# Delta rule on one Trainium2 core: where the read-back is issued, where beta is spread, and the layout of the output norms

## The diff under test

The layout ends with the four stores. Of the 64 transfers of the read-back SP issues 32 in the scores (after waiting for the stores) and 16 in the inversion, ahead of its stores of zeros; ACT issues the last 16 in the inversion, after its copies. POOL's products of beta and the diagonal move into the projection; they are kept, for all 16 tiles, in parts of `mkv` that are not in use yet (`spare`), and PE takes all of them at the start of the layout. In the output stage, the sum of squares is taken with tokens on partitions: root and reciprocal then work on 128 x 64 numbers a batch, ACT copies the result out to all channels of a head, and PE transposes it back into PSUM, where DVE reads it. All four batches are unrolled.

```diff
 phase_delta_project:
+        @block.gpsimd
+        def _(pool):
+            def diagonal(n, k):
+                pool.wait_ge(b_out, n + 3)
+                pool.tensor_tensor(spare(n), beta[:, ds(n, 1), :].rearrange("p o h -> p (o h)").unsqueeze(2)
+                                   .to_broadcast([P, H, C]),
+                                   st.c("eye16").unsqueeze(1).to_broadcast([P, H, C]), ALU.mult).then_inc(bx_ok, 1)
+            pipeline(pool, NT, 2, (0, diagonal))
 phase_delta_layout, PE:
-            pe.sem_inc(bt_ps, 2)
+            for n in range(NT):
+                b, tb = divmod(n, TB)
+                for hg in range(HG):
+                    last = pe.matmul(p_b[:, b * HG + hg, tb * CT:(tb + 1) * CT], spare(n)[:, hg * HP:(hg + 1) * HP, :],
+                                     st.c("heads"), start=True, stop=True)
+            last.then_inc(bt_ps, 1)
             with pe.Fori(0, TB) as tb:
...
-                    pe.wait_ge(bx_ok, n + 1)
-                    for hg in range(HG):
-                        last = pe.matmul(p_b[:, b * HG + hg, ds(tb * CT, CT)], bx[:, u, hg * HP:(hg + 1) * HP, :],
-                                         st.c("heads"), start=True, stop=True)
-                    last.then_inc(bt_ps, 1)
 POOL:
-                    pool.wait_ge(bt_ps, n + 1)
-                    pool.tensor_tensor(bx[:, u], beta[:, ds(t, 1), :]...
 SP:
-            sp.wait_ge(st_d, 16 * TB)
-            back = kvb_dram.rearrange("(b c j) (g h) w -> h j c b g w", b=B, j=C, g=HG)
-            for h in range(HP):
...
-                        sp.dma_start(mkv[h * C:(h + 1) * C, :, b * HG + hg, C:C + KVW],
-                                     back[h, :, :, b, hg, :]).then_inc(mkv_ld, 16)
+def read_back(eng, kvb_dram, mkv, mkv_ld, heads):
+    rows = kvb_dram.rearrange("(b c j) (g h) w -> h j c b g w", b=B, j=C, g=HG)
+    for h in heads:
+        for b in range(B):
+            for hg in range(HG):
+                eng.dma_start(mkv[h * C:(h + 1) * C, :, b * HG + hg, C:C + KVW],
+                              rows[h, :, :, b, hg, :]).then_inc(mkv_ld, 16)
 phase_delta_scores:
+        @block.sync
+        def _(sp):
+            sp.wait_ge(stored, 16 * TB)
+            read_back(sp, kvb_dram, mkv, mkv_ld, range(HP // 2))
 phase_delta_invert, SP first, ACT last:
+            read_back(sp, kvb_dram, mkv, mkv_ld, range(HP // 2, 3 * HP // 4))
...
+            read_back(act, kvb_dram, mkv, mkv_ld, range(3 * HP // 4, HP))
 phase_delta_out, ACT:
             def take_root(b, u):
-                for g in range(HG):
...
-                    act.activation(r[:, u, g, :], p_ms[g][:, :], ACT.Sqrt, bias=eps[:, :]).then_inc(root, 1)
+                act.wait_ge(ms_ps, b + 1)
...
+                act.activation(r[:, u % 2], p_ms[:, :, :], ACT.Sqrt, bias=eps[:, :],
+                               scale=DH ** -0.5).then_inc(root, 1)
+            def widen(b, u):
+                act.wait_ge(rec, b + 1)
+                for g in range(HG):
+                    act.activation(rx[:, u % 2, g], r[:, u % 2, :, g * HP:(g + 1) * HP].unsqueeze(3)
+                                   .to_broadcast([P, TB, HP, DH]), ACT.Copy).then_inc(wide, 1)
...
-            pipeline(act, B, 2, (0, square), (0, take_root), (1, take_y))
+            pipeline(act, B, B, (0, square), (1, take_root), (1, widen), (2, take_y))
 DVE:
+            def invert(b, u):
+                dve.wait_ge(root, b + 1)
+                dve.reciprocal(r[:, u % 2], r[:, u % 2]).then_inc(rec, 1)
             def normalise(b, u):
                 for g in range(HG):
-                    dve.reciprocal(r[:, u, g, :], r[:, u, g, :]).then_inc(rec, 1)
...
-                    dve.scalar_tensor_tensor(on[:, u, g, :], outputs(b, g), onw.tile[:, 0:1], r[:, u, g, :],
+                    dve.scalar_tensor_tensor(on[:, u % 2, g, :], outputs(b, g), onw.tile[:, 0:1], p_r[g][:, :],
                                              ALU.mult, ALU.mult).then_inc(on_ok, 1)
...
-            pipeline(dve, B, 2, (0, normalise), (1, take_stats))
+            pipeline(dve, B, B, (1, invert), (1, normalise), (2, take_stats))
 PE:
-                    pe.matmul(p_ms[g][:, :], st.c("mean_blk"), sq[:, u, g, :], start=True, stop=True).then_inc(ms_ps, 1)
+                for t in range(TB):
+                    for g in range(HG):
+                        last = pe.matmul(p_ms[:, t, g * HP:(g + 1) * HP], sq[:, u % 2, g, t * P:(t + 1) * P],
+                                         st.c("heads"), start=True, stop=True)
+                last.then_inc(ms_ps, 1)
+            def over_heads(b, u):
...
+                for g in range(HG):
+                    pe.wait_ge(wide, HG * b + g + 1)
+                    for t in range(TB):
+                        last = pe.matmul(p_r[g][:, t * P:(t + 1) * P], rx[:, u % 2, g, t, :, :],
+                                         st.c("ident"), start=True, stop=True)
+                    last.then_inc(r_ps, 1)
...
-            pipeline(pe, B, 2, (0, mean_squares), (1, project))
+            pipeline(pe, B, B, (0, mean_squares), (1, over_heads), (1, project))
```

More of the change, by code:

```diff
@@ L272, in _, with phase_delta_project @@
             dve.wait_ge(agg, NT)
-def phase_delta_project(nc, st, wall, qr, kvb, beta, norms, zeros):
+def phase_delta_project(nc, st, wall, qr, kvb, beta, norms, zeros, spare):
     W = 3 * D + H
@@ L282, in phase_delta_project @@
         eps, root, rstd = sem("eps"), sem("root"), sem("rstd")
+        bx_ok = sem("bx")
         xn_ok, xt_ps, xt_ok, proj = sem("xn"), sem("xt_ps"), sem("xt"), sem("proj")
@@ L364, in _, with phase_delta_layout @@
             pipeline(act, NT, 2, (0, take_xt), (1, take))
-def phase_delta_layout(nc, st, qr, kvb, beta, norms, kqt, kvb_dram, mkv, rates, mkv_ld):
+def phase_delta_layout(nc, st, qr, kvb, beta, norms, kqt, kvb_dram, rates, spare, stored):
     with ExitStack() as ctx:
@@ L372, in phase_delta_layout @@
         lim, root, rec, scal = sem("lim"), sem("root"), sem("rec"), sem("scal")
-        n_ok, t_ps, k_back, st_d = (sem(n) for n in ("n", "t_ps", "k_back", "st"))
+        n_ok, t_ps, k_back = (sem(n) for n in ("n", "t_ps", "k_back"))
         taken = [sem("taken_act"), sem("taken_dve")]
-        bx_ok, bt_ps, rate_ok = sem("bx"), sem("bt_ps"), sem("rate")
+        bt_ps, rate_ok = sem("bt_ps"), sem("rate")
         kq = sb("kq", [P, 2, 2, D])
-        bx = sb("bx", [P, 2, H, C])
         p_b = ps("p_b", [P, G, NC_])
@@ L449, in _ @@
                     take(act, tb, b, 0)
-            act.wait_ge(bt_ps, NT + 2)
+            act.wait_ge(bt_ps, 1)
             for k, sign in enumerate((1.0, -1.0)):
@@ L460, in _ @@
                     n, u, t = tb * B + b, b % 2, tb + b * TB
-                    pool.wait_ge(bt_ps, n + 1)
-                    pool.tensor_tensor(bx[:, u], beta[:, ds(t, 1), :].rearrange("p o h -> p (o h)").unsqueeze(2)
-                                       .to_broadcast([P, H, C]),
-                                       st.c("eye16").unsqueeze(1).to_broadcast([P, H, C]), ALU.mult).then_inc(bx_ok, 1)
                     pool.wait_ge(n_ok, 2 * n + 1)
@@ L474, in _ @@
                              kvb[:, :, :, :].rearrange("p (b t) h w -> p b t (h w)", b=B)[:, :, tb, :]
-                             ).then_inc(st_d, 16)
-            sp.wait_ge(st_d, 16 * TB)
-            back = kvb_dram.rearrange("(b c j) (g h) w -> h j c b g w", b=B, j=C, g=HG)
-            for h in range(HP):
-                for b in range(B):
-                    for hg in range(HG):
-                        sp.dma_start(mkv[h * C:(h + 1) * C, :, b * HG + hg, C:C + KVW],
-                                     back[h, :, :, b, hg, :]).then_inc(mkv_ld, 16)
+                             ).then_inc(stored, 16)
+def read_back(eng, kvb_dram, mkv, mkv_ld, heads):
[5 more added lines that the diff above has]
+                              rows[h, :, :, b, hg, :]).then_inc(mkv_ld, 16)
 def tiles():
@@ L497, in expand, with phase_delta_scores @@
                       st.c("pair").unsqueeze(1).unsqueeze(3).to_broadcast(shape), ALU.mult).then_inc(done, 1)
-def phase_delta_scores(nc, st, kqt, rates, mkv, att):
+def phase_delta_scores(nc, st, kqt, rates, mkv, att, kvb_dram, stored, mkv_ld):
     with ExitStack() as ctx:
@@ L553, in _, with phase_delta_invert @@
             pipeline(pe, NC_, 2, (0, scores))
-def phase_delta_invert(nc, st, rates, att, zeros, xs_dram, sum_dram, zero_sem):
+def phase_delta_invert(nc, st, rates, mkv, att, kvb_dram, mkv_ld, zeros, xs_dram, sum_dram, zero_sem):
     JB = 4
@@ L846, in phase_delta_out @@
         sb, ps, sem = opener(nc, ctx, "do")
-        sq_ok, ms_ps, eps_ok, root, rec, on_ok, y_ps, y_ok, stat, agg = (
-            sem(n) for n in ("sq", "ms_ps", "eps", "root", "rec", "on", "y_ps", "y", "stat", "agg"))
+        sq_ok, ms_ps, eps_ok, root, rec, wide, r_ps, on_ok, y_ps, y_ok, stat, agg = (
+            sem(n) for n in ("sq", "ms_ps", "eps", "root", "rec", "wide", "r_ps", "on", "y_ps", "y", "stat", "agg"))
```

(81 more changed lines are left out.)

## What the kernel has to compute

```python
q = x @ Wq; k = x @ Wk; v = silu(x @ Wv)          # split into heads
q, k = l2n(q), l2n(k); q = q * dh ** -0.5
beta = sigmoid(x @ Wb)                            # one number per token and head
def step(S, inp):
    qt, kt, vt, bt = inp
    v_pred = einsum('bhk,bhkv->bhv', kt, S)
    delta = (vt - v_pred) * bt[..., None]
    S = S + kt[..., None] * delta[:, :, None, :]
    return S, einsum('bhk,bhkv->bhv', qt, S)
o = scan(step, S0, (q, k, v, beta))
o = o * rsqrt(mean(o * o, axis=-1, keepdims=True) + EPS)   # over the 16 channels of a head
return (o * o_norm_weight).reshape(b, l, d) @ Wo
```

## The kernel as it stood

| what | value |
|---|---|
| median of 3 runs | 1639.15 us (1638.36 to 1641.8) |
| the profiled execution's own time | 1639.28 us |
| its span in the profile | 1637.5 us |
| mean granted TensorE clock | 0.856 of full speed |
| PE busy | 1246.5 us, 76% |
| DVE busy | 861.3 us, 53% |
| ACT busy | 567.4 us, 35% |
| POOL busy | 618.7 us, 38% |
| `mkv` read back | 64 transfers of 64 KB, 6.9 us each from issue to landing |

### Its profile

The page is one execution under the profiler, slowest core; times in us unless marked ns, Lnnn a source line. Parts: engine busy times, 40 slices in busy tenths (PEclk is TensorE's granted clock), DMA queues, the critical chain, the costliest instruction groups (busy, mean ns, idle before and its releaser), DMA issues. The chain is left out here.

```text
span 1637.5 us, 51189 instructions
## 1 busy us (share of the span) xinstructions
PE 1246.5 (76%) x17173; PEld 894.4 (55%) x17174; DVE 861.3 (53%) x3038; ACT 567.4 (35%) x1479; POOL 618.7 (38%) x684
## 2 busy tenths in 40 slices
PE   5760644888444829999999997088899999489994
PEld 2450534776332307777777775056576666256663
DVE  3450584746889004454545453653666664456664
ACT  3510211433431103333333332233454554433333
POOL 0030011463137744666666666154011112153443
PEclk9855555998755969999999999589899999799997
DMA  2049430000013759999999765500000000200001
GB/s 82 0 113 72 22 116 3 0 7 0 17 41 128 246 198 284 248 232 230 238 236 230 124 109 75 180 1 1 2 2 2 2 2 2 77 1 0 0 0 52
DMA packets 120955, 138.18 MB, mean 84 GB/s; under 512 B 43680, under 2 KB 105504, under 8 KB 120608
## 3 DMA queue, kind: packets, MB, share of 16 engines
q1 hardware_dynamic: 67920, 78.22, 18.9%
q0 software_dynamic: 27648, 34.21, 12.6%
q10 hardware_dynamic: 25296, 24.58, 5.2%
HBM read 140.61 MB, written 56.12 MB: 120 GB/s over the span
## 5 line engine op out<-in xcount | busy, mean ns | idle before, releaser
L1334 POOL DMA_INDIRECT sum_dram<-ex_y,ex_idx x160 | 249.0, 1556 | 161.9 <-DVE ex_y L1453 105.9
L1394 PE MATMUL ex_p_gv<-ex_w,ex_xt 128*128 x640 | 217.3, 462 | 0.0
L1405 PE MATMUL ex_p_y<-ex_w,ex_ht 128*128 x640 | 164.1, 379 | 0.0
L1448 DVE TENSOR_TENSOR ex_h<-ex_sg,ex_p_gv 128x176 f32<-128x176 f32 x160 | 54.1, 338 | 182.5 <-ACT ex_sg L1427 182.5
L1405 PEld LDWEIGHTS ex_p_y<-ex_w,ex_ht 128*128 128x128 f32 x640 | 121.5, 190 | 41.6
L1394 PEld LDWEIGHTS ex_p_gv<-ex_w,ex_xt 128*128 128x128 f32 x640 | 109.7, 192 | 34.4 <-issue 0.9
L1773 ACT ACTIVATE at_pt<-at_p_r 128x1024 f32<-128x1024 f32 (+3 forms) x128 | 89.9, 703 | 99.9 <-PE at_p_r L1850 93.7
L1726 POOL TENSOR_SCALAR_AFFINE_SELECT at_pt<-at_pt 128x512 f32<-128x512 f32 x64 | 40.6, 634 | 215.8 <-ACT at_pt L1773 215.8
L1164 POOL DMA_INDIRECT xs_dram<-ro_rows,ro_posu x96 | 93.4, 973 | 48.8 <-issue 27.4
L1850 PE MATMUL at_p_r<-at_q,ad_kt 32*128 32x128 f32 x1280 | 107.1, 295 | 0.4 <-ACT at_pt L1773 0.2
L1432 ACT ACTIVATE ex_ht<-ex_p_h 128x256 f32<-128x256 f32 x160 | 61.3, 383 | 126.1 <-PE ex_p_h L1371 126.1
(11 more groups left out here) (265 smaller groups left out, 2688.0 us busy)
## 6 DMA issues: line engine op xcount, KB each, us to landing
ex_w<-in_w_x SPq DMA_DIRECT2D x160, 608.0 KB
ex_xs<-xs_dram ACTq DMA_DIRECT2D x160, 134.5 KB, 3.8
xs_dram<-zeros SPq DMA_DIRECT2D x65, 134.5 KB, 3.1
sum_dram<-zeros SPq DMA_DIRECT2D x8, 538.0 KB, 4.5
kvb_dram<-kvb SPq DMA_DIRECT2D x4, 1024.0 KB
mkv<-kvb_dram SPq DMA_DIRECT2D x64, 64.0 KB, 6.9
cb_more<-sum_dram SPq DMA_DIRECT2D x8, 512.0 KB
sum_dram<-ex_y,ex_idx POOLq DMA_INDIRECT x160, 4.6
```

The costliest lines, as they stand in the source:

```text
L1334: pool.indirect_dma_start(sum_dram[k % NS], bass.IndirectOffsetOnAxis(idx[k % YB][:, 0:1], 0), y[k % YB][:, :], None, compute_op=ALU.add). ...
L1394: last = pe.matmul(p_gv[k % 2][:, 0:2 * FE], xt[:, k % 2, c, :], w_[:, ds(w, 1), c * 2 * FE:(c + 1) * 2 * FE].rearrange("p o f -> p (o f)" ...
L1405: last = pe.matmul(p_y[k % 2][:, 0:D], ht[:, k % 2, c, :], w_[:, ds(w, 1), own].rearrange("p o f -> p (o f)"), start=c == 0, stop=c == KF - 1)
```

## On the chip

Faster: a run takes 3.4% less time than it did.

| | before | after |
|---|---|---|
| median | 1640.47 us (4 runs) | 1583.74 us (4 runs, 1582.69 to 1586.23) |
| ratio, 95% interval | | 0.9656 [0.9638, 0.9675] |
| profiled execution, its span | 1639.28, 1637.5 us | 1584.08, 1582.4 us |
| start to layout | 72.2 us | 75.0 us |
| layout to scores | 101.3 us | 44.0 us |

The stage lengths are differences of the times at which the first instruction of each stage begins in the two timelines. The change makes the kernel 56.7 us faster, and the two traces differ by 55.1 us: -57.3 between layout and scores, -3.8 in the output stage, +2.8 ahead of the layout, and +3.6 in the routing, which the change doesn't touch.

A forecast was written before the change was run, and what follows sets the result against it. A stage ends only when its slowest engine does; TensorE was to bound the output stage. Terms: -55.5 + 1 - 3 + 0.5 - 8 = -65, so 1574 us, range 1562 to 1588.

The forecast's parts named there:

- main term: Between layout and scores: of the 57 us gap about 1.5 us of barrier stays, -55.5 us.
- The other two parts: Beta moved from layout to projection, -3 and +0.5 us; output stage with reciprocals on 64 columns, -8 us.
- transfers that land late: Read-backs moved beside scores and inversion: an allowance of +1 us for those that land late.
- half of the transfers fit beside the scores: 27.5 us beside scores of about 41; the other half plus 11 us of zero stores, 38.5, beside the inversion's 41.
- The way to slower that the forecast named: Two-queue transfers take twice 0.86 us, giving back 39; output stage at slow rate loses 20: about 1643 us, slower 0.02.
- The step that failed first: Layout: half a microsecond won per pair of tiles, less a longer TensorE start, -3 us; last diagonal delays projection's end, +0.5.
- the longer start: On TensorE in the layout: a cost without its own size, already taken off within the -3 us.
- The step that failed second: Output stage: TensorE becomes the bound at about 8 us a batch, with start and tail 38 us against 46, -8.

## Looking back

### Why the prediction was right in its main term, and where it missed

The forecast was 1574 us, in a range of 1562 to 1588; the kernel took 1583.74 us. It lies in the range because the read-back is most of the sum. The other two parts were to give 10.5 us together, and in the traces they gave 1.8.

**The main cause.** Before the change all engines stood for 57 us between the layout's last instruction and the first of the scores, while SyncE issued 64 transfers that no engine needed yet. After it DVE's idle time there is 1.40 us instead of 57.96, scores and inversion together last 82.9 us as before, and the first reader waits for DVE and not for a transfer. With the read-back alone moved the kernel took 1583.09 us, with the whole change 1583.74 us, against 1640.5 us before.

**The read-back.** The forecast took 55.5 us for the gap and gave 1 us back for transfers that land late. It measured 56.6 us, and nothing was given back. The reasoning, that half of the transfers fit beside the scores and the other half with the zero stores beside the inversion, held: with all of them issued by SyncE alone, 26.0 us of read-back and the zero stores behind them ended 34 us after the inversion's start, and the stage lasts 41 us. The way to slower that the forecast named, transfers on two queues at twice 0.86 us each, came in part and cost nothing. In the changed kernel SyncE's 16 transfers in the inversion took 13.4 us, 0.84 us each, but ScalarE's 16, beside them and beside the zero stores, took 28.28 us, 1.77 us each. ScalarE had nothing else to do there, and its last issue ended at 194.0 us, before the next stage began at 201.9; with SyncE alone the issue, zero stores included, ended at 195.3 us. Where the two engines shared the read-back in its old place, a transfer took 0.93 to 0.95 us.

**Two engines instead of another place.** This was not weighed ahead as a cause. With the 64 transfers left in place and shared between SyncE and ScalarE the gap fell from 57.96 to 33.41 us and the kernel took 1618.05 us; with them moved and SyncE alone the kernel took 1583.95 us. So two engines help where a read-back stands alone, and aren't needed once it lies beside work. The Trainium skill, DMA: Bandwidth & Descriptors, section Issuing engines are not separate DMA queues, says that starting transfers on several engines saves only the sequencers' time, usually small beside the transfer. Here what it saved was not small: 30.4 us of issue instead of 54.9 for the same bytes.

**The step that failed first: layout and projection.** The forecast gave the layout 3 us and charged the projection 0.5. It measured 0.8 us less for the layout's arithmetic (43.8 to 43.1 us) and 2.8 us more ahead of it, 2 us of loss instead of 2.5 of gain. In the layout the loop does win 7.3 us (36.6 to 29.3 us from the first transpose to the end of the copy of `rates`), but the products of beta, once spread over the loop, now stand in front as one block of 13.79 us, and the first transposes begin 13.8 us after the layout's start instead of 7.3. So the longer start costs 6.5 us. The forecast named it and didn't work it out: it gave the loop half a microsecond for each of eight pairs of tiles and kept 3 of these 4 us, which leaves 1 us for the start, though 16 tiles of 1.02 us were in its own row. The layout's first instruction and its first transposes in the kernel before:

```profile
72.24 0.43 DVE L398 TENSOR_SCALAR norms<-norms 128x512 f32<-128x512 f32 x1 [0.81 <-PEq L129]
...
79.51 1.09 PE L438 MATMUL dl_p_t<-cst,dl_kq 128*128 128x128 f32 x4 [4.98 <-DVE dl_kq L413]
```

With beta alone spread in the projection the kernel took 1642.16 us, ratio 1.002 (1.0001 to 1.0039): this part wins nothing.

In the projection DVE's normalisation became slower beside POOL's new products. The group of DVE's normalisation in the projection (busy us, mean ns | idle before), before and then after:

```profile
L302 DVE TENSOR_SCALAR dp_xn<-x_res,mean_var,rstd 128x256 f32 x14 | 5.7, 410 | 2.6 <-issue 1.9 <-PE dp_p_t L325 0.7
```

```profile
L303 DVE TENSOR_SCALAR dp_xn<-x_res,mean_var,rstd 128x256 f32 x14 | 7.6, 546 | 2.6 <-issue 1.9 <-PE dp_p_t L336 0.7
```

That is 1.9 us on the way to the transposes; POOL's last product, 0.62 us, then stands ahead of the barrier. By the Trainium skill, SBUF — State Buffer, section Who interferes with whom, such an instruction of VectorE can use a pair of SBUF ports that it shares with GpSimd, and whichever comes second waits. The trace agrees: the mean is 546 ns against 410, and the slow ones, of 0.77 to 0.80 us, start together with a product of POOL (62.01 us and 62.03 us in one tile), while the others keep 0.41 to 0.44 us. In the layout, where these products left, the reverse is seen: half of DVE's products with the queries had taken 0.83 to 0.84 us and half 0.42, and now all take 0.41 to 0.42 us.

**The step that failed second: the output stage.** The forecast was 38 us at 8 us a batch, 8 us less than before; it measured 42.2 us, 3.8 less. The pace was right: the projections of the first three batches begin 8.13 us apart. The start was mis-sized: the first projection begins 13.0 us into the stage, when start and tail together were to take about 6. TensorE ran the first three groups of products at a granted clock of about half (0.53 from 341 to 352 us), in 3.22, 3.56 and 3.69 us; at full clock the same groups took 1.85, 1.85 and 2.03 us. That is 4.7 us, and it covers the 4.2 us that were missing; this is worked out from the durations, as no run had the stage start at full clock. With the new output stage alone in the kernel before, it lasted 41.9 us, began as slowly, and the kernel took 1634.62 us against 1640.5.

The slow start could have been read from the stage as it was before, where the first products and the first projection took 2.92 and 5.41 us, against 1.98 and 3.62 later:

```profile
395.49 2.92 PE L925 MATMUL do_p_ms<-do_sq,cst 128*128 128x512 f32 x4 [2.52 <-ACT do_sq L872]
...
405.38 5.41 PE L932 MATMUL do_p_y<-w_delta_out,do_on 128*128 128x256 f32 x16 [1.99 <-DVE do_on L900]
...
411.78 1.98 PE L925 MATMUL do_p_ms<-do_sq,cst 128*128 128x512 f32 x4 [0.99 <-ACT do_sq L872]
```

The 3.8 us that the stage did win are made up of three parts. Up to the first projection it lost 2.3 us (10.7 to 13.0), from the first projection to the last it won 3.1 us (25.7 to 22.6), and from there to its end 3.0 us (9.6 to 6.6). The last of these is the clock: the last projection took 6.76 us before, at 0.55 of full speed and after TensorE had waited 5.29 us for DVE, and 3.72 us after the change, at full clock and after a wait of 0.84 us. So the shorter reciprocals themselves won only some 3 us: the projections began 8.2 to 9.0 us apart before and begin 8.13, 8.13 and 6.35 us apart now, as products, transposes and projection fill 7.6 us of TensorE's time in a batch.

**What stays open.** The parts that measured nothing or little alone, beta (ratio 1.002, 1.0001 to 1.0039) and the output stage (0.9968, 0.9949 to 0.9988), don't add up exactly with the read-back to the whole; the intervals, each some 6 us wide or more, allow it. The 3.6 us that the routing took longer in the profiled run lie in GpSimd's wait between its last scatter and the next stage: 12.1 us before, 15.7 after, but 10.8 to 12.8 us in the five other kernels traced, 11.1 with only the read-back moved and 12.8 in the changed kernel with SyncE as the only issuer. It looks like spread from run to run; no run was made to settle it.

### What to carry to other kernels

Where a stage ends with transfers that nobody reads in the next stage, look at the idle time of all engines between the last instruction and the next barrier: here it was worth its full length, as the issue fitted beside later work of the other engines, and one engine did. Sharing the issue between two engines was the weaker remedy (1618.05 us against 1583.09), for a read-back that can't be moved. When small products are pulled out of a loop and put ahead of it, compare their whole sum with the time in which the engine idled there already: here 13.79 us of them delayed the loop by 6.5 us, nearly all that the loop won. And work given to an idle GpSimd can have a price on VectorE, as here 546 ns instead of 410.

### What the runs showed of the hardware that was not expected

- The page's row of DMA shows 9 of 10 busy during the read-back in the kernel before, with 128 byte packets on one queue, and yet the DMA engines were not at their end: 64 KB transfers ran at 72 GB/s from one engine's queue and at 122 GB/s from two, with a DMA share of 1.58 and 1.64 in the same view.
- After 3.67 us of idle time TensorE was busy without a break for 13.8 us with products of 8 columns, and its granted clock stayed at 0.50, the 1.2 GHz level, although it had been 1.00 in the projection shortly before. In the output stage 16 products of that shape took 1.85 us at full clock, 0.12 us each, against 0.22 us each here.
